# The causal mask of the transposed scores moves from TensorE to VectorE, and the order around it changes

## What was changed

The transposed mask `maskt` is a new constant, and VectorE adds it in PSUM (`mask_transposed`) in place of two matmuls per head pair; the exponential waits for that addition. The low part of the intermediate of the even slices of the batches is computed on GpSimd (`inter_low` there, semaphore `lo_pool`). On TensorE `scores` of the first pair stands after the up product and that of the second after the gate product; on VectorE `inter(N)` stands ahead of the first `maxima`; on ScalarE the exponential of the first pair stands ahead of the high copy of the odd slice, except in the round that ends a tile.

```diff
...
@@ -229,6 +232,14 @@
         def score_pairs(c, u):
 
             return (c, 2 * u + 4) if u < 2 else (c + 1, 2 * u - 4)
+
+        def low_on_pool(N):
+
+            f, n = divmod(N, NT)
+            return n % 2 == 0 and batch(2 * f - 4 + n // 8)
+
+        def lows_on_pool(N):
+            return sum(low_on_pool(k) for k in range(N + 1))
 
         def value_pairs(c, u):
 
...
@@ -302,15 +313,17 @@
 
         @block.gpsimd
         def _(pool):
-            for t, v in ((ident, 0.0), (identb, 0.0), (mask, 0.0), (mhalf, -0.5), (epst, EPS), (shift, EXP_SHIFT)):
+            for t, v in ((ident, 0.0), (identb, 0.0), (mask, 0.0), (maskt, 0.0), (mhalf, -0.5), (epst, EPS), (shift, EXP_SHIFT)):
                 pool.memset(t[:], v).then_inc(const_init, 1)
-            pool.wait_ge(const_init, 6)
+            pool.wait_ge(const_init, 7)
             for t in (ident, identb):
                 pool.affine_select(out=t[:, :], in_=t[:, :], compare_op=ALU.not_equal, fill=1.0, base=0,
                                    pattern=[[-1, P]], channel_multiplier=1).then_inc(const_done, 1)
 
             pool.affine_select(out=mask[:, :], in_=mask[:, :], compare_op=ALU.is_ge, fill=MASKED, base=0,
                                pattern=[[-1, P]], channel_multiplier=1).then_inc(const_done, 1)
+            pool.affine_select(out=maskt[:, :], in_=maskt[:, :], compare_op=ALU.is_ge, fill=MASKED, base=0,
+                               pattern=[[1, P]], channel_multiplier=-1).then_inc(const_done, 1)
             pool.memset(Vx[:, :, :, :, 3 * HD], 1.0).then_inc(vx_ones, 1)
 
             def inv_std(k):
...
@@ -345,6 +358,11 @@
                 xt = X[:, 2 * j:2 * j + 2, :]
                 pool.wait_ge(yn_a, 2 * (j + 1))
                 pool.tensor_tensor(xt, xt, bo_sb[:].unsqueeze(1).to_broadcast([P, 2, D]), ALU.add).then_inc(xb_done, 1)
+
+            def inter_low(N):
+                pool.wait_ge(hi_done, N + 1)
+                pool.tensor_tensor(il[:, N % 2, :], T[:, N % 2, :], ih[:, N % 2, :].bitcast(F32),
+                                   ALU.subtract).then_inc(lo_pool, 1)
 
             def p_low(c, p):
                 k = 8 * c + p
...
@@ -364,6 +382,8 @@
                         for n in (n0, n0 + 1):
                             if n in ROUND_AT:
                                 w_low(ROUND_AT[n])
+                    if batch(c):
+                        inter_low(NT * f + n0)
                     if u == 0 and batch(c + 2):
                         inv_std_att(c + 2)
                     if u == 0 and batch(c - 1):
...
@@ -373,10 +393,11 @@
                         v_remainder(c + 1)
                     if u == 2 and batch(c + 1):
                         v_third(c + 1)
+                    if batch(c):
+                        p_low(c, 2 * u)
                     if u == 1 and odd and f + 1 < 2 * TILES:
                         inv_std(f + 1)
                     if batch(c):
-                        p_low(c, 2 * u)
                         p_low(c, 2 * u + 1)
 
         @block.scalar
...
@@ -439,7 +460,7 @@
 
             def exps(c, p):
                 k = 8 * c + p
-                act.wait_ge(st_ready, k + 1)
+                act.wait_ge(st_masked, k + 1)
                 if k >= 2:
                     act.wait_ge(pl_done, k - 1)
                 act.activation(Pf[:, p % 2], ps[:, SCORE:SCORE + 2, 0:384], ACT.Exp, bias=shift[:, 0:1]).then_inc(exp_done, 1)
...
@@ -490,9 +511,12 @@
                         y_high_att(c + 2)
                     if last:
                         y_high(f + 1, 0, GATE)
-                    inter_high(N + 1)
+                        inter_high(N + 1)
                     if batch(c):
                         exps(c, 2 * u)
+                    if not last:
+                        inter_high(N + 1)
+                    if batch(c):
                         p_high(c, 2 * u)
                     if u == 0 and batch(c + 1):
                         qk_high(c + 1, 1)
...
@@ -636,6 +660,13 @@
                 dve.tensor_reduce(mx[:, hf, 1, pp, :], ps[:, SCORE:SCORE + 2, 0:256], AX.X, ALU.max)
                 dve.tensor_reduce(mx[:, hf, 0, pp, :], ps[:, SCORE:SCORE + 2, 256:384], AX.X, ALU.max).then_inc(mx_done, 1)
 
+            def mask_transposed(c, p):
+                k = 8 * c + p
+                dve.wait_ge(st_ready, k + 1)
+                part = ps[:, SCORE:SCORE + 2, 0:2 * P].rearrange("p a (b q) -> p a b q", b=2)
+                dve.tensor_tensor(part, part, maskt[:].unsqueeze(1).unsqueeze(1).to_broadcast([P, 2, 2, P]),
+                                  ALU.add).then_inc(st_masked, 1)
+
             def negative_max(c, hf):
                 dve.wait_ge(mx_done, 8 * c + 4 * hf + 4)
                 if c > 0:
...
@@ -682,7 +713,7 @@
                 dve.wait_ge(o_ready, c + 1)
                 dve.tensor_tensor(xt, xt, ps[:, MISC, :].rearrange("p (t d) -> p t d", t=2), ALU.add).then_inc(ax_done, 1)
 
-            dve.wait_ge(const_done, 3)
+            dve.wait_ge(const_done, 4)
             stats(0)
             dequant(0)
             normalise(0)
...
@@ -696,21 +727,25 @@
                     n0 = 8 * odd + 2 * u
                     N = NT * f + n0
                     last = odd and u == 3 and f + 1 < 2 * TILES
+                    k, q = (c - 1, 7) if u == 0 else (c, 2 * u - 1)
+                    if batch(k):
+                        mask_transposed(k, q)
                     if u == 0 and not odd and f > 0:
                         x_update(f - 1)
                     if u == 3 and batch(c - 1):
                         add_attention(c - 1)
+                    if u == 1 and batch(c + 1):
+                        qk_low(c + 1, 1)
+                    inter(N)
                     j, p = score_pairs(c, u)
                     if batch(j):
                         maxima(j, p)
-                    if u == 1 and batch(c + 1):
-                        qk_low(c + 1, 1)
-                    inter(N)
                     if u == 0 and batch(c + 2):
                         stats_att(c + 2)
                     if f == 0 and n0 in ROUND_AT:
                         dequant(ROUND_AT[n0])
-                    inter_low(N)
+                    if not batch(c):
+                        inter_low(N)
                     if u == 0 and batch(c + 1):
                         v_add(c + 1)
                     if u == 3 and batch(c + 2):
...
@@ -728,6 +763,8 @@
                     if u == 3 and batch(c + 2):
                         qk_low(c + 2, 0)
                     inter(N + 1)
+                    if batch(c):
+                        mask_transposed(c, 2 * u)
                     if f == 0 and n0 + 1 in ROUND_AT:
                         dequant(ROUND_AT[n0 + 1])
                     if u == 1 and batch(c + 2):
...
@@ -806,7 +843,10 @@
                 if n == 0 and f > 0:
                     pe.wait_ge(x_done, 2 * f)
                 pe.wait_ge(hi_done, N + 1)
-                pe.wait_ge(lo_done, N + 1)
+                if low_on_pool(N):
+                    pe.wait_ge(lo_pool, lows_on_pool(N))
+                else:
+                    pe.wait_ge(lo_done, N + 1 - lows_on_pool(N))
                 for s in range(SUB):
                     tok = slice(P * s, P * s + P)
                     o = ps[:, ACC + s // 2, D * (s % 2):D * (s % 2) + D]
...
@@ -910,11 +950,8 @@
                     r = slice(0, 6 * HD + 6)
                     pe.matmul(ps[:, SCORE + a, 128:384], KS[r, b, p, a, 0:P], QS[r, b, p, a, 0:2 * P], start=True, stop=False,
                               skip_group_check=True)
-                    pe.matmul(ps[:, SCORE + a, 0:128], KS[r, b, p, a, P:2 * P], QS[r, b, p, a, P:2 * P], start=False, stop=False,
-                              skip_group_check=True)
-                for a in range(2):
-                    mm = pe.matmul(ps[:, SCORE + a, 0:256], mask[:, :], identb[:].unsqueeze(1).to_broadcast([P, 2, P]),
-                                   start=False, stop=True, skip_group_check=True)
+                    mm = pe.matmul(ps[:, SCORE + a, 0:128], KS[r, b, p, a, P:2 * P], QS[r, b, p, a, P:2 * P], start=False,
+                                   stop=True, skip_group_check=True)
                 mm.then_inc(st_ready, 1)
 
             def values(c, p):
...
@@ -958,7 +995,7 @@
                                            start=(kt == 0 and i == 0), stop=(kt == KT - 1 and i == 2))
                 mm.then_inc(o_ready, 1)
 
-            pe.wait_ge(const_done, 3)
+            pe.wait_ge(const_done, 2)
             transpose_y(0, 0, GATE)
             transpose_y(0, 1, UP)
             for c in STEPS:
...
@@ -968,9 +1005,9 @@
                     j, p = score_pairs(c, u)
                     maxed = min(8 * B, 8 * j + p + 2)
                     gate(f, n0)
+                    up(f, n0)
                     if batch(j):
                         scores(j, p, 8 * c + 2 * u if batch(c) or c == B else 0)
-                    up(f, n0)
```

(5 more changed lines are left out.)

## The computation

```python
def _L0_ffn_ref(x, ...):            # weights dequantised from 4-bit codes, MLP_DIM 2048
    gate = jnp.einsum('th,nh->tn', xt, Wg)
    up = jnp.einsum('th,nh->tn', xt, Wu)
    gelu = jnp.tanh(0.7978845608028654 * (gate + 0.044715 * gate ** 3)) * gate * 0.5 + gate * 0.5
    inter = gelu * up
    out = jnp.einsum('tn,hn->th', inter, Wd)
...
def _L0_attn_ref(x, Wqkv, b_qkv, Wout, b_out):
    qkv = x @ Wqkv.T + b_qkv
...
    scores = jnp.einsum('bqhd,bkhd->bhqk', q, k) * scale
    scores = scores + bias[None, :, None, :]
    scores = jnp.where(causal[None, None, :, :], scores, -1000000000.0)
    p = jax.nn.softmax(scores, axis=-1)
    ctx = jnp.einsum('bhqk,bkhd->bqhd', p, v).reshape(B, S, D)
    return ctx @ Wout.T + b_out
...
x = x + 0.5 * _L0_ffn_ref(_layernorm(x, axis=-1), ...)
x = x + _L0_attn_ref(_layernorm(x, axis=-1), ...)
x = x + 0.5 * _L0_ffn_ref(_layernorm(x, axis=-1), ...)
```

## Where the time went without the edit

| what | value |
|---|---|
| time, median of 3 | 726.27 us |
| profiled execution, its own time | 726.73 us |
| its span in the trace | 724.9 us |
| PE busy | 693.9 us (96%) |
| DVE busy | 467.4 us (64%) |
| ACT busy | 420.1 us (58%) |
| POOL busy | 189.3 us (26%) |
| PE busy from 235 to 330 us, of 95 us | 94.23 us |
| DVE busy from 235 to 330 us | 69.81 us |
| ACT busy from 235 to 330 us | 73.66 us |
| idle of PE before L911 (transposed scores), all | 4.2 us |
| mask matmuls, L916 | 128, mean 272 ns |
| mask addition on DVE, L633 | 64, mean 694 ns |
| maxima, L636 | 64, mean 692 ns |
| exponential, L445 | 64, mean 889 ns |
| low part of the intermediate on DVE, L598 | 128, mean 709 ns |
| low part of the probabilities on POOL, L354 | 64, mean 1658 ns |

### Profiler output for the unedited kernel

One profiled execution on the slowest core, in us unless ns is written; L12 is line 12 of the kernel. 1 busy time (PEld: TensorE's weight loads), 2 busy tenths in 40 slices (PEclk: granted clock), 3 DMA queues, 4 the chain that ended last, 5 costly groups with the idle time before them and its releaser, 6 DMA issues.

```text
span 724.9 us, 12946 instructions
## 1 busy us (share of the span) xinstructions
PE 693.9 (96%) x5024; PEld 600.8 (83%) x5024; DVE 467.4 (64%) x941; ACT 420.1 (58%) x622; POOL 189.3 (26%) x158
## 2 busy tenths in 40 slices
PE   2898999999999999999999999999999999999997
PEld 1677788888888888888898888888888888888886
DVE  7778853478667787676887766877575643353333
ACT  2434433333877877877877876787778742233222
POOL 4434300010243434324424333432333220000000
PEclk9999999999999999999999999999999999999999
DMA  7522000233203303303204106015000000000000
GB/s 231 165 65 82 1 9 0 45 44 45 45 2 46 45 1 45 46 1 57 33 1 71 20 6 83 3 24 87 12 2 2 1 30 1 0 1 30 1 1 29
DMA packets 23181, 25.64 MB, mean 35 GB/s; under 512 B 2386, under 2 KB 19794, under 8 KB 23122
## 3 DMA queue, kind: packets, MB, share of 16 engines
q1 hardware_dynamic: 23122, 24.83, 17.6%
HBM read 9.80 MB, written 2.10 MB: 16 GB/s over the span
## 4 chain that ended last, share of the span: by engine, by line
PE 75%; DVE 11%; ACT 8%; issue 5%; DMA 1%; DVEq 0%; SPq 0%; ACTq 0%
PE ps L777 41%; PE ps L813 7%; PE ps L815 7%; PE ps L816 7%; DVE T L594 3%; ACT Pf L445 2%; DVE dT L577 2%; ACT L402 2%; PE ps L934 2%; PE ps L911 2%; PE ps L957 2%; PE ps L875 2%; PE ps L916 1%; PE ps L856 1%; DVE il L598 1%
## 5 line engine op out<-in xcount | busy, mean ns | idle before, releaser
L777 PE MATMUL ps<-yT,WG 128*128 128x512 f32 x768 | 205.4, 403 | 3.7 <-ACT T L402 1.9
L777 PE MATMUL ps<-yT,WU 128*128 128x512 f32 x768 | 201.8, 398 | 0.0
L777 PEld LDWEIGHTS ps<-yT,WU 128*128 128x128 f32 x768 | 142.7, 190 | 29.7 <-POOL WU L332 0.4
L594 DVE TENSOR_TENSOR T<-ps,T 128x512 f32<-128x512 f32 x128 | 88.1, 689 | 113.8 <-PE ps L777 93.4
L777 PEld LDWEIGHTS ps<-yT,WG 128*128 128x128 f32 x768 | 136.1, 190 | 28.3 <-issue 2.3
L354 POOL TENSOR_TENSOR Pl<-Pf,Ph 128x768 f16<-128x768 f32 x64 | 105.9, 1658 | 191.6 <-ACT Ph L452 191.4
L813 PE MATMUL ps<-WD,ih 128*128 128x256 f32 x512 | 149.3, 292 | 6.4 <-DVE il L598 6.2
L406 ACT ACTIVATE ih<-T 128x512 fp32r<-128x512 f32 x128 | 80.9, 632 | 128.6 <-DVE T L594 128.2
L816 PE MATMUL ps<-WD,il 128*128 128x256 f32 x512 | 144.0, 281 | 0.0
L815 PE MATMUL ps<-WD,ih 128*128 128x256 f32 x512 | 143.7, 281 | 0.0
L402 ACT ACTIVATE T<-ps 128x512 f32<-128x512 f32 x128 | 76.5, 598 | 111.6 <-PE ps L777 111.0
(11 more groups left out here) (98 smaller groups left out, 796.1 us busy)
## 6 DMA issues: line engine op xcount, KB each, us to landing
QS<-HL SPq DMA_DIRECT2D x48, 128.0 KB, 4.6
KS<-HL SPq DMA_DIRECT2D x48, 128.0 KB, 4.5
out<-X SPq DMA_DIRECT2D x8, 256.0 KB, 2.3
X<-in_x SPq DMA_DIRECT2D x1, 1536.0 KB, 10.4
pk<-in_gate_pk SPq DMA_DIRECT2D x4, 256.0 KB, 2.7
sc<-in_gate_sc SPq DMA_DIRECT2D x4, 256.0 KB, 2.7
pk<-in_up_pk SPq DMA_DIRECT2D x4, 256.0 KB, 2.7
sc<-in_up_sc SPq DMA_DIRECT2D x4, 256.0 KB, 3.0
```

What stands on the lines that cost most here:

```text
L594: dve.tensor_tensor(T[:, N % 2, :], ps[:, UP, :], T[:, N % 2, :], ALU.mult).then_inc(inter_done, 1)
L777: mm = pe.matmul(out, w[:, a, kt, col], b(kt), start=(kt == 0 and j == 0), stop=(kt == KT - 1 and j == 2))
```

## Expected

TensorE was taken as the bound, busy 94.23 of 95 us mid-batch. New waits of 5 to 6 us per batch against 1.7 us saved lose about 3.3 us in each of 8 batches, 26 us: 750 us, range 722 to 768.

## On the chip

New time over old: 1.091, so slower.

The changed kernel takes 793.18 us (median of 4 runs, 792.96 to 793.46) against 726.29 us: 66.9 us more, a ratio of 1.091 (95% interval 1.090 to 1.093). It was forecast slower, at 750 us with an upper end of 768 us; the measured time lies above that range.

What follows compares the result with a forecast made beforehand.

Steps and rivals of the forecast that it cites:

- What TensorE saves: On TensorE, two mask matmuls fewer per head pair: about 0.21 us each pair, 13.6 us for 64 pairs, alone giving 712.7 us.
- The chain of the second round: Second round of a batch: exponential and GELU 1.7 us later; TensorE stalls about 1.7 us for GELU, 0.9 us for maxima.
- The other rounds: Remaining rounds of a batch: transposed scores' wait for the exponential grows 0.3 to 1.3 us; first round's second maxima about 1 us late.
- the wait of a round's second scores for the maxima of its first: TensorE in a batch's second round: second scores wait for first maxima, behind the multiplication after GELU, another 0.9 us.
- The low parts on GpSimd: Low parts moved from VectorE to GpSimd: free VectorE of 0.7 us per round, already counted, and aren't on the path.
- The strongest way to the other side: VectorE and ScalarE have slack, waits overlap, TensorE stays the limit: 10 of 13.6 us kept, 716 us; chance of faster 0.22.

## Review

### Why the prediction was right in its direction and wrong in its size

**The main cause.** The mask addition puts VectorE, in its program order, between TensorE's transposed scores and ScalarE's exponential. The exponential is the head of a chain that TensorE waits for: on ScalarE the 16-bit copy of the probabilities, a table load and GELU; then TensorE's gate product, and the next scores, which wait for VectorE's row maxima behind GELU. With the two mask matmuls per pair back on TensorE and everything else of the change kept the kernel took 738.4 us, so 54.8 of the 66.9 us hang on it. A large part is the place rather than the work. A round has two head pairs and so two additions, and a batch, the attention of one sequence, has four rounds. The second addition of each round stood behind statistics, normalisation and remainders that belong to later work; with it moved ahead of them, and the same instructions, the kernel took 760.7 us, 32.5 us less.

**What TensorE saves** was put at 13.6 us, 0.21 us for the two mask matmuls of a pair. The starts around them give a little less. From the transposed scores of a pair's second head to the instruction behind the gate product that follows it is 1.78 us before (289.34 to 291.12 us) and 1.62 us after (307.14 to 308.76 us), so 0.16 us per pair and about 10 us in all. No run shows the saving by itself: in the middle of the batches TensorE went from 94.23 to 81.30 us busy in 95 us, so what was taken from it turned into waiting.

**The chain of the second round** was named rightly, and undersized. The prediction had the exponential 1.7 us later, a stall of TensorE for GELU of 1.7 us and one for the maxima of 0.9 us. Measured from the transposed scores, the exponential started 2.6 us later (3.57 us behind them, before 0.98 us), with stalls of 1.21 us for the exponential, 1.34 us for GELU and 0.79 us for the maxima, and the round went from 12.1 to 15.7 us. What failed is the length of VectorE's queue ahead of the addition: only the remainder of q and k was counted, with its end read from the kernel before, where the normalisation of the next batch took 0.73 us and was done 0.9 us ahead of the transposed scores. In the changed kernel it began with them, ran beside a GpSimd operation of 1.75 us and took 2.07 us itself. This comes from the new orders: with the mask back on TensorE, and also with the low parts back on VectorE, the normalisation still took over 2 us, and with the mask alone on VectorE, on the orders of before, it took 0.73 us.

**The other rounds** are where most of the error is. The prediction gave 5 to 6 us of new waits per batch, less 1.7 us saved, and took 3.3 us net, the lower end of that, and 26 us in all; measured are 66.9 us in all, 8.4 us per batch. With the saving added back, the new waits are about 10 us per batch and not 5 to 6. The prediction gave these rounds small waits, without what stands ahead of the additions in them. In every second batch the statistics and the normalisation of the next tile, 1.6 and 2.7 us, stand right ahead of an addition. One such round took 12.94 us before and 15.63 us after, and 14.06 us with the addition moved ahead of them. It also counted the wait of a round's second scores for the maxima of its first in a single round, 0.9 us per batch; measured are 16.8 us in all, 2.1 us per batch, and with the first maxima back ahead of the multiplication by up the kernel took 773.1 us, 20.1 us less.

**The low parts on GpSimd** (the rounding remainders of the MLP's intermediate, one per round moved) were said not to be on the path, beyond the 0.7 us per round of VectorE's time that they free. That time is what matters: with them back on VectorE the kernel took 814.2 us, 21.0 us more or 0.66 us per round, of the 0.85 us that one takes there. With the addition on VectorE, most of its work between GELU and the second maxima is on the path.

**The strongest way to the other side**, that idle shares of a quarter on VectorE and ScalarE are slack and the waits overlap, did not happen. The loop through the engines had little slack although no engine in it was full: VectorE was busy for 68.24 of 95 us in the batches.

**The orders.** All of the change but the mask costs 12.0 us where the mask is on TensorE (738.4 us against 726.4). The mask alone, on the orders of before, cost 38.3 us (765.2 us), of which some is a granted clock of 0.97 of full speed in its batches. The two sum to 50 us and together cost 66.9 us, so about 17 us or more come from having both. What the scores one product later and the exponential ahead of the MLP's high copy are worth each was not run alone and stays open.

### What to carry to other kernels

Moving work from the engine that bounds a kernel to one with idle time lost here because the work came to stand between two other engines. In such a case count the whole queue that is ahead of the moved instruction in program order, in each kind of round, and take its position as a cost of its own. VectorE's busy share of 72% in the batches was no measure of slack here, as the loop passed through several engines. If such an operation must be there, issue it ahead of work that nothing waits for yet: here that alone was worth 32.5 us.

### What the runs showed of the hardware that wasn't expected

A VectorE normalisation of 128x256 elements in SBUF, 0.41 us by itself, took 1.75 us when it started 0.15 us after a GpSimd operation of 1.75 us, and ended 0.15 us after that one. The kernel before has the same pair of instructions apart from each other (0.73 us for two normalising instructions against 2.07 us). The new orders brought them together in six of eight batches, also in the kernel with the mask on TensorE, where the exponential doesn't wait behind the normalisation. With the addition behind it, it does. The low part of 128x512 elements took 1.27 us on GpSimd and 0.73 us on VectorE, and moving 32 of them to the slower engine was still worth 21 us.
